# One core: earlier token weights, a candidate bank per chunk parity and a stacked f16 state-space step in an audio tower

### What does this kernel compute?

```python
z = sigmoid(xz_t + h @ Wwz.T + bwz)
r = sigmoid(xr_t + h @ Wwr.T + bwr)
c = tanh(xc_t + h * r @ Ww.T + bw)
h = z * h + (1 - z) * c
```

### What does the change do?

1. SP issues W1 and W2 ahead of x groups 2 and 3; VectorE's scaling waits for W1 alone, and TensorE waits for W2 at its first "down".
2. The candidate gate takes a whole bank per chunk parity, 6 or 1, so `gate_inputs` i = 4, 5 write a bank from which nobody reads and wait for tanh c no more. Bank 1 must be filled too: bits_set counts four products.
3. The scan step is one f16 product over stacked parts. The 32 x 32 transition is held four times side by side, so the state appears on 128 partitions in four copies; `a_stack` holds high and low parts of the transition, `s_stack` high and low parts of the state, and their product sums the four cross terms. ACT makes the high part after tanh c (`ssm_high`), VectorE the low part after h_lo (`ssm_low`). Steps up to the first of chunk 2 stay f32, with 128 weight columns. `discretize` issues 8 VectorE instructions for 2, and `stack_transition` 5 behind the last bias rows.
4. The result is one VectorE instruction at j = 8 (0.5 is added to the stored residual on POOL); POOL's `result` goes, and `copy_states` waits for h_lo too.
5. `transpose_x2(0)` and its copy move from n=7, m=0 to n=7, m=2.

The diff, cut:

```diff
@@ SP
+            sp.dma_start(W1_sb[:], ...).then_inc(w1_in, 16)
+            sp.dma_start(W2_sb[:, 0:MC - 1, :], ...).then_inc(w2_in, 16)
+            sp.dma_start(W2_sb[0:ML, MC - 1, :], ...).then_inc(w2_in, 16)
             for g in range(2, NP):
                 load(g)
-            sp.dma_start(W1_sb[:], ...).then_inc(tok_in, 16)
...
@@ banks
-        ps_gate = [ps[:, 4 + g, :].rearrange("p (q m t b) -> p q m t b", q=2, m=KH, t=CH) for g in range(3)]
-        ps_s = [bank(0, N, CT // 2), bank(3, N, CT // 2)]
+        ps_rz = [ps[:, 4 + g, :].rearrange("p (q m t b) -> p q m t b", q=2, m=KH, t=CH) for g in range(2)]
+        ps_c = [bank(b, 128, KH * CT).rearrange("p (m t b) -> p m t b", m=KH, t=CH) for b in (6, 1)]
+        ps_s = [bank(0, 128, CT // 2), bank(3, 128, CT // 2)]
+        ps_a = bank(1, 128, 128)
@@ POOL
-                pool.tensor_copy(hres[:, bass.ds(c * DM, DM)], h2[:]).then_inc(h2_stored, 1)
+                pool.tensor_scalar(hres[:, bass.ds(c * DM, DM)], h2[:], 0.5, None, ALU.add).then_inc(h2_stored, 1)
             def copy_states(c, half):
+                pool.wait_ge(h_lo_done, CH * c + s0 + CH // 2)
-            def result(c, first):
...
@@ ACT
+            def ssm_high(c, k):
+                act.wait_ge(s_done, CH * c + k + 1)
+                a.activation(s_stack[:], states[:, k * NB:(k + 1) * NB], ACT.Copy,
+                             scale=H_SCALE).then_inc(shi_done, 1)
-                    if n == NG - 1 and m == 0:
+                    if n == NG - 1 and m == 2:
                         copy_x2T(0)
@@ ACT, recurrence, after tanh c
+                    if scan_2 and j < CH - 1 and (c + 2, j + 1) != (NCH - 1, CH - 1):
+                        ssm_high(c + 2, j + 1)
@@ DVE
-            dve.wait_ge(tok_in, 48)
+            dve.wait_ge(w1_in, 16)
             def discretize():
+                for i in range(NCOPY):
+                    v.scalar_tensor_tensor(out=AbarT[0:N, i, :], in0=XY[0:N, 1, :], scalar=2.0 * S_SCALE,
+                                           in1=eye_s[:], op0=ALU.mult, op1=ALU.subtract).then_inc(bar_done, 1)
                 dve.wait_ge(b_psum, 1)
+                for i in range(NCOPY):
+                    v.tensor_scalar(BbarT[:, i, :], bank(0)[:, 0:N], dtcol[:, 0:1], S_SCALE, ALU.mult,
+                                    ALU.mult).then_inc(bar_done, 1)
+            def stack_transition():
...
+            def ssm_low(c, k):
+                dve.wait_ge(shi_done, CH * c + k + 1 - SF)
+                v.scalar_tensor_tensor(out=s_stack[2 * N:128, :], in0=states[2 * N:128, k * NB:(k + 1) * NB],
+                                       scalar=H_SCALE, in1=s_stack[2 * N:128, :], op0=ALU.mult,
+                                       op1=ALU.subtract).then_inc(slo_done, 1)
             add_rows(NG - 1)
+            stack_transition()
+            ssm_low(2, 0)
@@ DVE, recurrence, after h_lo
+                    if c + 2 < NCH and j < CH - 1 and (c + 2, j + 1) != (NCH - 1, CH - 1):
+                        ssm_low(c + 2, j + 1)
+                    if not first and j == RESULT_AT:
+                        result(c - 1)
+            def result(c):
...
+                v.scalar_tensor_tensor(out=res[:], in0=tanh_o[:], scalar=0.5, in1=hres[:, bass.ds(c * DM, DM)],
+                                       op0=ALU.mult, op1=ALU.add).then_inc(res_done, 1)
@@ PE
             def ssm_step(c, k, first=False):
+                if CH * c + k <= SF:
+                    if not first:
+                        pe.wait_ge(s_done, CH * c + k)
+                    weights, state = AbarT[:].rearrange("p c n -> p (c n)"), states[:, k0 * NB:(k0 + 1) * NB]
+                else:
+                    pe.wait_ge(slo_done, CH * c + k - SF)
+                    weights, state = a_stack[:], s_stack[:]
+                mm(ps_s[k // (CH // 2)][:, k1 * NB:(k1 + 1) * NB], weights, state,
                    start=False, stop=(k1 == CH // 2 - 1), skip_group_check=True).then_inc(s_psum, 1)
@@ PE, serial slot with k == CH
+                        mm(ps_a, copies[:].rearrange("p c n -> p (c n)"), AbarT[:].rearrange("p c n -> p (c n)"),
+                           start=True, stop=True).then_inc(a_psum, 1)
@@ PE, down
+                if p == 0:
+                    pe.wait_ge(w2_in, 32)
-                    if n == NG - 1 and m == 0:
+                    if n == NG - 1 and m == 2:
                         transpose_x2(0)
@@ PE, junction
-            for g in range(3):
-                mm(bank(4 + g), ident_bf[:], w_first[:, g].rearrange("p k h -> p (k h)"), start=True,
+            pe.wait_ge(ast_done, 5)
+            for b in (4, 5, 6, 1):
+                mm(bank(b), ident_bf[:], w_first[:, 0].rearrange("p k h -> p (k h)"), start=True,
                    stop=True).then_inc(bits_set, 1)
@@ PE, recurrence
-                        if i // KH == 2:
-                            pe.wait_ge(c_done, t + 1)
                         gate_inputs(c + 1, i)
```

More of the change, by code:

```diff
@@ L84, in audio_tower @@
     S0 = -(-NS // 2)
-    assert CT == 128 and DM == 128 and KH == 2 and CP * NB == 128 and PT % CT == 0 and HT <= 512 and H == 256
+    NCOPY = 128 // N
+    SF = 2 * CH
+    assert CT == 128 and DM == 128 and KH == 2 and CP * NB == 128 and PT % CT == 0 and HT <= 512 and H == 256 and N == 32
     with ExitStack() as ctx:
@@ L156, in audio_tower @@
         Dn = sb("Dn", [128, N])
-        AbarT = sb("AbarT", [128, N])
-        BbarT = sb("BbarT", [DM, N])
+        AbarT = sb("AbarT", [128, NCOPY, N])
+        eye_s = sb("eye_s", [N, N])
+        copies = sb("copies", [128, NCOPY, N])
+        a_clamped = sb("a_clamped", [128, 128])
+        a_rest = sb("a_rest", [128, 128])
+        a_stack = sb("a_stack", [128, 128], F16)
+        BbarT = sb("BbarT", [DM, NCOPY, N])
         states = sb("states", [128, CT])
+        s_stack = sb("s_stack", [128, NB], F16)
         wnat = sb("wnat", [128, 3, KH, H])
@@ L284, in audio_tower @@
         s_done = sem("s_done")
+        a_psum = sem("a_psum")
+        ast_done = sem("ast_done")
+        shi_done = sem("shi_done")
+        slo_done = sem("slo_done")
         p_psum = sem("p_psum")
@@ L437, in _ @@
             pool.memset(expo_ln[:], -0.5).then_inc(consts, 1)
-            for z in (XY[:].rearrange("p a n -> p (a n)"), Dn[:], negMT[:], AbarT[:], states[:]):
+            for z in (XY[:].rearrange("p a n -> p (a n)"), Dn[:], negMT[:], AbarT[:].rearrange("p c n -> p (c n)"), states[:]):
                 pool.memset(z, 0.0).then_inc(consts, 1)
@@ L449, in _ @@
             pool.tensor_scalar(eye2[:], ident[:, 0:N], 2.0, None, ALU.mult).then_inc(bf_ident, 1)
+            pool.tensor_scalar(eye_s[:], ident[0:N, 0:N], S_SCALE, None, ALU.mult).then_inc(bf_ident, 1)
+            for i in range(NCOPY):
+                pool.tensor_copy(copies[:, i, :], ident[:, 0:N]).then_inc(bf_ident, 1)
             pool.dma_start(bias_rows[0:MC - 1, :],
@@ L501, in copy_states, with body @@
                                  ).then_inc(hchunk_done, 1)
-            def result(c, first):
[L504 to L514, removed]
+            def body(c, first, last):
                 if not first:
@@ L540, in _ @@
             body(0, True, False)
-            body(1, False, False, True)
-            for c in range(2, NCH - 1):
+            for c in range(1, NCH - 1):
                 body(c, False, False)
@@ L716, in _ @@
                         act.wait_ge(c_w_psum, 1)
-                        a.activation(WCT[:], bank(3)[0:N, 0:DM], ACT.Copy).then_inc(wct_done, 1)
+                        a.activation(WCT[0:N, :], bank(3)[0:N, 0:DM], ACT.Copy).then_inc(wct_done, 1)
             ssm_tanh(2, 0)
+            ssm_high(2, 0)
             for i in range(3 * KH):
-                act.wait_ge(bits_set, i // KH + 1)
+                act.wait_ge(bits_set, i // KH + 1 if i < 2 * KH else 4)
                 seed_gate(0, i)
             def gate(c, j, g):
-                return ps_gate[g][:, c % 2, :, j, :]
+                return gate_columns(g, c)[:, :, j, :]
             def halves(tile):
@@ L996, in body @@
                                     ALU.subtract).then_inc(h_lo_done, 1)
+                    if c + 2 < NCH and j < CH - 1 and (c + 2, j + 1) != (NCH - 1, CH - 1):
+                        ssm_low(c + 2, j + 1)
+                    if c + 3 < NCH and j == CH - 1:
+                        ssm_low(c + 3, 0)
                     if first and j == 0:
@@ L1021, in _ @@
             v.tensor_tensor(logit[:], ps_o, bo_bc[:], ALU.add).then_inc(logit_done, 1)
+            result(NCH - 1)
         @block.tensor
@@ L1101, in ssm_input @@
             def ssm_input(c, half):
-                mm(ps_s[half], BbarT[:], xlnT[:, bass.ds(c * CT + half * (CT // 2), CT // 2)], start=True,
+                mm(ps_s[half], BbarT[:].rearrange("p c n -> p (c n)"), xlnT[:, bass.ds(c * CT + half * (CT // 2), CT // 2)], start=True,
                    stop=False, skip_group_check=True)
             def ssm_step(c, k, first=False):
```

(7 more changed lines are left out.)

65 lines of the change are left out of this document (43 added, 22 removed).

### Where does the old version spend its time?

The page is one execution under the profiler, slowest core; times in us unless marked ns, Lnnn a source line. Parts: engine busy times, 40 slices in busy tenths (PEclk is TensorE's granted clock), DMA queues, the critical chain, the costliest instruction groups (busy, mean ns, idle before and its releaser), DMA issues. The chain is left out here.

```text
span 996.5 us, 40786 instructions
## 1 busy us (share of the span) xinstructions
PE 890.0 (89%) x17497; PEld 735.9 (74%) x17497; DVE 512.9 (51%) x3153; ACT 359.1 (36%) x1673; POOL 87.8 (9%) x228
## 2 busy tenths in 40 slices
PE   7299999999989989989989989989989989998875
PEld 4156565766878878878878878878878878887765
DVE  2314243522555565555555555565555655655654
ACT  3236444522333333333333333333333333333322
POOL 2102021410000000000000000000000000000000
PEclk9999999985555555555555555555555555555555
DMA  3200000000000000000000000000000000000000
GB/s 101 88 1 2 1 1 1 1 1 1 3 3 6 6 3 6 6 3 6 6 4 6 6 4 6 6 4 5 6 3 6 6 3 6 6 3 6 7 3 8
DMA packets 7321, 8.62 MB, mean 9 GB/s; under 512 B 1112, under 2 KB 6426, under 8 KB 7140
## 3 DMA queue, kind: packets, MB, share of 16 engines
q1 hardware_dynamic: 6833, 6.00, 2.1%
q0 software_dynamic: 256, 0.01, 0.0%
q10 hardware_dynamic: 50, 0.00, 0.0%
HBM read 4.70 MB, written 1.31 MB: 6 GB/s over the span
## 5 line engine op out<-in xcount | busy, mean ns | idle before, releaser
L1266 PE MATMUL ps<-h_hi,w_first 128*128 128x8 f16 x2560 | 268.8, 171 | 61.1 <-DVE h_hi L386 61.1
L1266 PEld LDWEIGHTS ps<-h_hi,w_first 128*128 128x128 f16 x2560 | 223.2, 105 | 109.3 <-DVE h_hi L386 109.3
L1266 PE MATMUL ps<-h_hi,w_rest 128*128 128x8 f16 x5120 | 276.8, 168 | 0.0
L1266 PEld LDWEIGHTS ps<-h_hi,w_rest 128*128 128x128 bf16 x5120 | 242.5, 105 | 2.4
L734 ACT ACTIVATE tanh_r<-ps 128x16 f32<-128x16 f32 x320 | 58.6, 183 | 304.0 <-PE ps L1272 304.0
L1272 PE MATMUL ps<-h_lo,w_first 128*128 128x8 f16 x2560 | 159.9, 168 | 0.1
L972 DVE SCALAR_TENSOR_TENSOR rh_hi<-tanh_r,hseq 128x16 f16<-128x16 f32 x320 | 58.4, 183 | 185.3 <-ACT tanh_r L734 185.3
L1266 PE MATMUL ps<-rh_hi,w_rest 128*128 128x8 f16 x2560 | 139.0, 168 | 0.0
L1266 PE MATMUL ps<-rh_hi,w_first 128*128 128x8 f16 x1280 | 136.9, 173 | 2.2 <-DVE rh_hi L972 0.4
L386 DVE TENSOR_TENSOR_SCAN h_hi<-coef,addend 128x32 f16<-128x32 f32 x320 | 72.1, 225 | 105.3 <-ACT addend L744 105.3
L1266 PEld LDWEIGHTS ps<-rh_hi,w_rest 128*128 128x128 bf16 x2560 | 122.1, 105 | 0.0
(11 more groups left out here) (183 smaller groups left out, 1234.4 us busy)
## 6 DMA issues: line engine op xcount, KB each, us to landing
x_sb<-in_x SPq DMA_DIRECT2D x4, 500.0 KB
out<-res SPq DMA_DIRECT2D x20, 64.0 KB, 2.0
W_sb<-in_L_tok_W SPq DMA_DIRECT2D x1, 637.6 KB
W_sb<-in_L_tok_W SPq DMA_DIRECT2D x1, 384.0 KB
wnat<-in_L_ffn_Wwr SPq DMA_DIRECT2D x1, 256.0 KB, 4.1
wnat<-in_L_ffn_Wwz SPq DMA_DIRECT2D x1, 256.0 KB, 3.1
wnat<-in_L_ffn_Ww SPq DMA_DIRECT2D x1, 256.0 KB, 4.8
dft_sb<-in_dft SPq DMA_DIRECT2D x1, 157.8 KB
```

Source lines behind the costliest of these rows:

```text
L1266: mm(gate(c, j, g, m), w[:, m * 128:(m + 1) * 128], state[:, k * NB:(k + 1) * NB], start=False, stop=False, skip_group_check=True)
```

### What were the times without the change?

| | |
|---|---|
| runs of the kernel before, median (lowest to highest) | 1008.35 us (1005.76 to 1010.98), 3 runs |
| profiled execution | 998.29 us |
| its span | 996.5 us |
| busy: PE, PEld | 890.0 us (89%), 735.9 us (74%) |
| busy: DVE, ACT, POOL | 512.9 us (51%), 359.1 us (36%), 87.8 us (9%) |
| first and last tanh_r of the recurrence | 243.58 and 988.92 us |

### What happened to the run time?

The kernel now needs 5.5% less time.

The changed kernel takes 944.9 us (median of 4 runs, 942.86 to 949.37) against 1007.06 of 4 runs of the kernel before: a ratio of 0.9452, 95% interval 0.9395 to 0.9508. 955 was forecast, with 944 to 974 as its range.

The account below looks back on a forecast made before the run. The prediction took the 320-step recurrence at half clock, its f32 scan product the last wait, to bound the kernel; terms summed to -53.9 us, 944.4 profiled and 954.5 median, forecast as 955, range 944 to 974.

Parts of the forecast that it names:

- case A: Token loop: the full clock holds in n=7 once x2's transpose is moved; 954.5 us median, chance 0.45.
- f16 step: Recurrence: 287 scan products leave f32, each step falling from 2.28 to 2.20 us; -23.0 us.
- j=14: Recurrence, ssm_out step: TensorE's wait for the last state shrinks with the f16 scan product; 18 x 0.113 = -2.0 us.
- Candidate wait: Recurrence, j=11 and 12: gate_inputs no longer waits for tanh c, 38 steps each 0.353 us shorter; -13.4 us.
- Result on VectorE: Recurrence, j=7 and 8: POOL's result goes, its copy runs before rh_hi; 19 x 0.173 = -3.3 us.
- W1 earlier: Head: W1 no longer waits for x2, x3 and W2; -7.8 us, between -6.3 and -12.8.
- Wider weights: Before the recurrence: f32 scan steps load 128 columns, +0.08 us per load; +4.2 us, plus +1.9 in n=7.
- discretize: Token loop, n=5: six more VectorE operations delay TensorE's ssm_input by 0 to 0.6 us; +0.3 us.
- case C: Rival: a discretize stall of 1 us or more in n=5 takes the clock earlier; 985 us, chance 0.10.
- n=7: Last token group: moving x2's transpose removes a 0.6 us stall and the full clock holds; -8.2 us together.
- the junction: Between n=7 and recurrence: products at full clock -0.8 us, bits_set waiting for stack_transition +0.8 us.
- every total gets 10.06 added at the end: Profile to median: the profiled execution was 10.06 us below its runs' median, so 944.4 profiled became 954.5.

Follow-up runs that it names:

- e1: The kernel before with every part of the change except the f16 scan step and its wide weights; 966.25 us (4 runs).
- e2: The changed kernel with the wait for tanh c put back ahead of gate_inputs i=4, 5, banks still by parity; 956.29 us (one run).
- e7: The changed kernel with the result back in two POOL instructions and the residual stored by a copy, copy_states still waiting for h_lo; 941.43 us (one run).
- e6: The changed kernel with x groups 2 and 3 issued ahead of W1 and W2 again, the separate waits kept; 955.37 us (one run).
- e3: The changed kernel with the transpose of x2 and its copy back at m=0 of n=7; 962.76 us (4 runs).
- e11: The changed kernel again, unaltered, on the chip of the two runs that go on from it; 943.14 us (median of 6 runs).
- e8: The changed kernel with W1 loaded in two transfers (partitions 0 to 95, 96 to 100) and stack_transition moved into n=7; 937.31 us (median of 6 runs).
- e9: The changed kernel with the scan steps of chunks 7 to 9 as f32 products with 128 weight columns; 958.82 us (one run).
- e5: The changed kernel with W1's load in two transfers, partitions 0 to 95 and 96 to 100; 937.59 us (one run).

### Why was the prediction right, and where its steps were off?

The direction, case A and the range were right; 955 was 10 too high. Profile against profile the sum was -53.9 and the result -48.9, so the terms were too good by 5, and the step from profile to median was wrong by more. The recurrence came out 2.3 short of its terms, the head 1.5, and the falls of the clock took 8.2; the stretch from the bias rows of n=4 to the first tanh_r came out 7.4 better than its terms and hid most of that. 944.9 lies 0.9 above the lower end of the range, so that the range holds it is in part luck.

- **f16 step**, -23.0, and **j=14**, -2.0: 22.9 measured for both (e1), 20.9 and 2.0. A plain step loses the 0.08 of the forecast; j=3 loses next to nothing (2.283 in e1, 2.274 in the changed kernel), which is over half of what is missing. **Candidate wait**, -13.4: 13.1 (e2). These were read from periods of the trace of before, with and without the cause.
- **Result on VectorE**, -3.3: 3.4 beside f32 steps (e1 against before), 1.1 beside the f16 step (e7). The step that failed is "so the copy behind them runs earlier, before rh_hi": true at j=7 and 8, but the addition on POOL that replaced the residual's copy was costed at nothing, and with part 3 in place it meets h_hi at j=3. Added up from run to run, 745.3 - 728.8 = 16.5 for parts 2 and 4 (13.3 at j=11 and 12, 3.4 at j=7 and 8) and 22.9 for part 3 make the 39.4.
- **W1 earlier**, -7.8: -6.34. The order is worth about what the lower bound said (6.3; 5.8 in e6); of the 1 us for W2 and the half above the bound nothing is seen outside the scatter of that start (e6).
- **Wider weights**, +4.2 in n=5 and 6, +1.9 in n=7: e1 against e2 shows -0.99 in n=6 and -0.98 in n=7. The failing step is "+0.08 per load, two loads a step": it took the load's duration for its cost. In e1's timeline the load of 32 columns (first fence) starts 0.55 after the engine's last load, when the up pair before it is about over, though the state it needs was done at 192.00; in e2's (second fence) the load of 128 columns starts inside the up pair (193.66 to 194.55), and the step comes sooner:

```profile
192.56 0.14 PEld L1112 LDWEIGHTS ps<-states,AbarT 128*32 128x32 f32 x2 [0.55 <-ACT states L631]
```

```profile
194.07 0.51 PEld L1177 LDWEIGHTS ps<-states,AbarT 128*128 128x128 f32 x2
...
194.39 0.29 PE L1177 MATMUL ps<-states,AbarT 128*128 128x8 f32 x2
```

  Two steps with an up pair between them are 1.00 apart in e1 (loads at 191.56 and 192.56) and 0.88 in e2 (products at 193.51 and 194.39).
- **discretize**, +0.3 (0 to 0.6): 0.52 of idle TensorE. What answers to the earlier trace rows in the timeline:

```profile
184.63 1.69 POOL L495 TENSOR_TENSOR neghalf<-absim,neghalf 101x320 f32<-101x320 f32 x2
184.68 1.89 DVE L945 SCALAR_TENSOR_TENSOR AbarT<-XY,eye_s 32x32 f32<-32x32 f32 x4
```

  Four operations last about as long as POOL's two, as the rule quoted for case C had it, but the stall was half of the 1 us that C needed, and the clock held: C did not happen. At j=3 of the recurrence the rule's full wait is not seen: the scan h_hi is over at 597.79, POOL's addition beside it at 597.96 (e7).
- **n=7**: with the wider weights taken out, -9.9 from n=5's bias rows on to the first tanh_r was measured (-1.89 - 11.00 + 1.01 and the 1.97 above) where -10.1 stood in the sum (its 23 us x 0.42 is 9.7, written as 9.5). Part 5 made it: e3. The term that failed in it is the junction, at nothing in the sum (-0.8 for its products, +0.8 for bits_set) and +1.01 in the trace: behind the 0.98 us wait for stack_transition the clock falls, at 230.4, and the products after it run at half clock. In e1, without that wait, it holds for 8.6 us behind the bias rows of n=7.
- **What no term had**: +8.2 for the falls in n=2 and n=4 (2.63 + 5.55). The prediction asked only whether the clock of n=7 holds.
- **"every total gets 10.06 added at the end"** is what made 955 of 944.4, and it failed: the changed kernel's profile is not 10 below its median but 4.5 above it. It took the distance of one execution for a property of the measurement. What scatters is the head and the token loop (e11). Of e8's runs the fastest has the highest mean granted clock (932.1 us at 0.617) and the slowest the lowest (944.6 at 0.584); those between are not in that order. No fall came ahead of n=7 in before's profiled execution, which helped it, but no other execution of that kernel has a trace. Five of its 19 runs made beside the experiments (994.22 to 1011.14 us) are faster than 998.29, so the profile was no rare one, and the three runs that gave the 10.06 lie in the slower half. Without the step the forecast would have been 944.4, against 944.9 in the median; that these agree is luck as well, as the terms were 5 too good and the changed kernel's profile is 4.5 above its median.

### What carries over to other kernels?

Price a step by the period with and without it, where the trace has both; a duration of a load or a transfer alone says neither what hides it nor what it holds up. Before a profile is scaled to a median, look at whether its clock rows are typical. And a load's number of partitions and the stride of a moving operand are cheap to change: with the move of stack_transition they gave 943.14 - 920.57 = 22.6 us here, as much as the f16 step.

### What had not been expected of the hardware

- Beside the products of the token loop a scan step with weight loads of 128 columns costs less than one with 32, though each load lasts longer (186 to 192 ns against 106 to 110, both at full clock): 0.07 us less per step (0.99 over the 14 steps of n=6). In the recurrence it was the other way round: 0.21 per step with 128 columns (e9), 0.08 with 32.
- At full clock a strided f32 moving operand nearly doubles a product's time (4.46 against 2.32 us for eight), at half clock it hardly matters (4.49 against 4.26). Nine falls of the clock came right behind such strided stretches although TensorE counts as busy in all of them.
- A load of 101 partitions in one transfer instead of 96 and 5 in two held the head for 7.8 us (e5).
